# Two wide attentions: a second PSUM bank for the output, the softmax totals spread by DMA one step ahead, fp32r for the turning of the maxima, and both P V key tiles of a step issued together

## What was changed

- The output of P V gets two PSUM banks, used by even and odd steps in turn. Their room comes from the bank of the totals, which now shares 128 columns of the second score bank.
- The four spreading products and ScalarE's copy are gone. Eight DMAs on SyncE's queue copy the inverted totals, each from one row to 64 partitions. VectorE's multiplication into the context (`normalise`) moves from the even window into the next odd one, ahead of its last maxima. The output projection moves from the odd windows to the even ones.
- The small products that gather the totals move ahead of the turning of the maxima, and now wait for all maxima of the window before; the second score tile of that window waits for the reciprocal.
- The maxima and the identity that turns them are fp32r instead of fp32.
- Both key tiles' P V of a window stand together, ahead of the first transposed scores.
- The weights get three slots instead of two, and are loaded further ahead. The loop of windows is one longer at the end.

```diff
@@ -485,16 +485,16 @@
         to_rows = tmp("z_to_rows", [P, 2, 32])
-        nm = tmp("neg_max", [P, 2, Q])
+        nm = tmp("neg_max", [P, 2, Q], F32R)
+        ident_r = tmp("ident_r", [P, P], F32R)
         tick = tmp("tick", [P, 1])
         ctx_t = tmp("ctx_t", [P, S])
-        yg = core.h[:, 2 * S:3 * S].rearrange("p (q d) -> p q d", q=Q)
+        yg = core.h[:, 3 * S:4 * S].rearrange("p (q d) -> p q d", q=Q)
         rzb = core.h[:, 2 * S:3 * S]
-        more_sums = core.h[:, 0:S], core.h[:, 3 * S:4 * S]
+        more_sums = core.h[:, 0:S], core.h[:, S:2 * S]
         key_sums = lambda j: zs[:, j % 2, :] if j % 4 < 2 else more_sums[j % 2]
-        spread = core.h[:, S:2 * S].rearrange("p (q d) -> p q d", q=Q)
         s_ps, p_ps = psum("s_ps", [P, 2, S]), psum("p_ps", [P, 2, S])
-        qk_ps, o_ps, z_ps, y_ps = (psum(n, [P, S]) for n in ("qk_ps", "o_ps", "z_ps", "ya_ps"))
+        qk_ps, y_ps, o_ps = psum("qk_ps", [P, S]), psum("ya_ps", [P, S]), psum("o_ps", [P, 2, S])
 
         batch = lambda g: g // G
         in_batch = lambda g: g % G
@@ -503,37 +503,51 @@
         max_rows = lambda j: slice(other(j).start, other(j).start + Q)
-        turned = s_ps[0:Q, 1, 0:P]
+        turned, z_ps = s_ps[0:Q, 1, 0:P], s_ps[:, 1, P:2 * P]
...
-                    sp.dma_start(wq_s[:, g % 2, :], wq[in_batch(g), :, :]).then_inc(wslot[g % 2].sem, 16)
-                    sp.dma_start(wk_s[:, g % 2, :], wk[in_batch(g), :, :]).then_inc(wslot[g % 2].sem, 16)
-
-                load(0)
-                load(1)
+                    sp.dma_start(wq_s[:, g % WS, :], wq[in_batch(g), :, :]).then_inc(wslot[g % WS].sem, 16)
+                    sp.dma_start(wk_s[:, g % WS, :], wk[in_batch(g), :, :]).then_inc(wslot[g % WS].sem, 16)
+
+                def spread_totals(g):
+                    sp.wait_ge(*z_inverse(g + 1))
+                    if g:
+                        sp.wait_ge(*ctx_made(g))
+                    for c in range(Q):
+                        for h in range(2):
+                            row = 32 * c + 16 * h
+                            sp.dma_start(rzb[half(h), c * P:(c + 1) * P], rz[row:row + 1, :].unsqueeze(1).broadcast_to([1, DV, P]))\
+                              .then_inc(z_spread.sem, 16)
+
+                for g in range(WS):
+                    load(g)
                 sp.dma_start(wo_sb[:], wo.rearrange("g f n -> f g n")).then_inc(loaded.sem, 16)
                 sp.dma_start(bo_sb[:], bo.broadcast_to([P, P])).then_inc(loaded.sem, 16)
-                for g in range(2, NG):
-                    sp.wait_ge(*w_split(g - 1))
-                    load(g)
+                sp.wait_ge(*w_split(1))
+                load(3)
+                for g in range(NG):
+                    if g + 4 < NG:
+                        sp.wait_ge(*w_split(g + 2))
+                        load(g + 4)
+                    spread_totals(g)
 
...
@@ -570,19 +584,15 @@
-                pool.memset(spread, 0.0).then_inc(cleared.sem, 1)
+                pool.tensor_tensor(ident_r[:], core.ident[:], core.zeros[:, 0:P], ALU.add).then_inc(cleared.sem, 1)
                 pool.memset(to_rows[:], 0.0).then_inc(cleared.sem, 1)
                 pool.wait_ge(*cleared(2))
-                pool.affine_select(out=spread.rearrange("p q (h d) -> p q h d", h=2),
-                                   in_=spread.rearrange("p q (h d) -> p q h d", h=2), compare_op=ALU.not_equal, fill=1.0,
-                                   base=0, pattern=[[-32, Q], [-16, 2], [0, DV]], channel_multiplier=1)\
-                    .then_inc(cleared.sem, 1)
                 for h in range(2):
                     pool.memset(to_rows[:, h, h * 16:h * 16 + 16], 1.0).then_inc(cleared.sem, 1)
                 for m in (q_b, k_b):
...
@@ -619,6 +629,8 @@
                     if i == 1 and j:
 
                         pe.wait_ge(*max_placed(j))
+                        if j % 2 == 0 and j >= 4:
+                            pe.wait_ge(*z_inverse((j - 4) // 2 + 1))
                     if j or i >= 2:
                         pe.wait_ge(*neg_max(j * Q + i - 1))
                     mm = pe.matmul(s_ps[:, i % 2, 0:keys(i)], q_st[:, j % QR, i * P:(i + 1) * P], k_a[:, j % 4, 0:keys(i)],
@@ -631,7 +643,7 @@
                 def turn_max(j):
 
                     pe.wait_ge(*neg_max((j + 1) * Q))
-                    pe.matmul(turned, nm[:, j % 2, :], core.ident[:], start=True, stop=True).then_inc(max_turned.sem, 1)
+                    pe.matmul(turned, nm[:, j % 2, :], ident_r[:], start=True, stop=True).then_inc(max_turned.sem, 1)
 
                 def scores_t(j, i):
                     if j or i >= 2:
@@ -646,13 +658,13 @@
 
                 def times_v(g, c):
 
-                    if c == 0:
-                        pe.wait_ge(*ctx_made(g))
+                    if c == 0 and g >= 2:
+                        pe.wait_ge(*ctx_made(g - 1))
                     pe.wait_ge(*(masked(2 * g + 2) if causal else probs((2 * g + 1) * Q + c + 1)))
                     for h in range(2):
                         j = 2 * g + h
                         f = (in_batch(g) * 2 + h) * DV
-                        mm = pe.matmul(o_ps[half(h), seen(c)], core.v[:, batch(g) * Q + c, f:f + DV], pt[:, j % 4, c, seen(c)],
+                        mm = pe.matmul(o_ps[half(h), g % 2, seen(c)], core.v[:, batch(g) * Q + c, f:f + DV], pt[:, j % 4, c, seen(c)],
                                        start=c == 0, stop=c == Q - 1, skip_group_check=True)
                     if c == Q - 1:
                         mm.then_inc(o_full.sem, 1)
@@ -660,18 +672,13 @@
                 def totals(g):
 
                     pe.wait_ge(*z_summed(2 * g + 2))
-                    pe.wait_ge(*ctx_made(g))
+                    pe.wait_ge(*z_inverse(g))
+                    pe.wait_ge(*neg_max(min(2 * g + 4, NJ) * Q))
                     for h in range(2):
                         for c in range(Q):
-                            mm = pe.matmul(z_ps[32 * c:32 * c + 32, 0:P], to_rows[:, h, :], key_sums(2 * g + h)[:, c * P:(c + 1) * P],
+                            mm = pe.matmul(z_ps[32 * c:32 * c + 32, :], to_rows[:, h, :], key_sums(2 * g + h)[:, c * P:(c + 1) * P],
                                            start=h == 0, stop=h == 1, tile_position=(0, 32 * c), skip_group_check=True)
                     mm.then_inc(z_full.sem, 1)
-
-                def spread_totals(g):
-                    pe.wait_ge(*z_inverse(g + 1))
-                    for c in range(Q):
-                        mm = pe.matmul(z_ps[:, c * P:(c + 1) * P], spread[:, c, :], rz[:], start=True, stop=True)
-                    mm.then_inc(z_spread.sem, 1)
 
                 def project_out(g):
                     pe.wait_ge(*ctx_made(g + 1))
@@ -691,43 +698,41 @@
                     has_t = 1 <= j <= NJ
                     if j < NJ:
                         scores(j, 0)
+                    if has_v and chunk:
+                        totals(g)
                     if has_t:
                         turn_max(j - 1)
                     if has_v:
                         times_v(g, chunk)
+                        times_v(g, chunk + 1)
                     if has_t:
                         scores_t(j - 1, 0)
                     if j < NJ:
                         scores(j, 1)
-                    if has_v and chunk:
-                        totals(g)
                     if has_t:
                         scores_t(j - 1, 1)
                     if j < NJ:
                         scores(j, 2)
-                    if has_v:
-                        times_v(g, chunk + 1)
                     if has_t:
                         scores_t(j - 1, 2)
-                    if has_v and chunk:
-                        spread_totals(g)
                     if j < NJ:
                         scores(j, 3)
                     if has_t:
                         scores_t(j - 1, 3)
                     if j % 2:
-                        if j >= 5:
-                            project_out((j - 5) // 2)
                         if (j + 3) // 2 < NG:
                             project((j + 3) // 2, 0, k_made(j + 3))
-                    elif j // 2 + 1 < NG:
-                        project(j // 2 + 1, 1, q_made(j + 4))
+                    else:
+                        if j >= 6:
+                            project_out((j - 6) // 2)
+                        if j // 2 + 1 < NG:
+                            project(j // 2 + 1, 1, q_made(j + 4))
 
                 project(0, 0, None)
                 project(0, 1, q_made(2))
                 project(1, 0, k_made(2))
                 pe.wait_ge(*loaded(32))
-                for j in range(NJ + 4):
+                for j in range(NJ + 5):
                     window(j)
 
             @block.scalar
@@ -749,14 +754,6 @@
                         act.wait_ge(*o_full((j - 4) // 2 + 1))
                         act.wait_ge(*z_summed(j - 3))
```

(58 more changed lines are left out.)

## The computation

```python
def attn(x, Wq, Wk, Wv, Wo, bo):          # x: (4, 512, 128), after the layer norm
    b, s, _ = x.shape
    q = (x @ Wq).reshape(b, s, 16, 64)    # the same for k and v
    scores = jnp.einsum('bqhd,bkhd->bhqk', q, k) * 64 ** -0.5
    # layer 3 only: scores = where(causal, scores, -inf)
    attn = jax.nn.softmax(scores, axis=-1)
    out = jnp.einsum('bhqk,bkhd->bqhd', attn, v).reshape(b, s, 1024)
    return out @ Wo + bo
```

## The kernel as it stood

| | |
|---|---|
| Time, median of 3 runs | 2638.87 us (2635.08 to 2639.13) |
| The profiled execution | 2632.71 us, span 2630.7 us |
| TensorE (PE) busy, whole span | 2164.1 us (82%) |
| VectorE (DVE) busy, whole span | 1781.1 us (68%) |
| ScalarE (ACT) busy, whole span | 1305.8 us (50%) |
| GpSimd (POOL) busy, whole span | 1035.3 us (39%) |
| 200 to 400 us, within the first attention | PE 194.40, DVE 141.42, ACT 126.25, POOL 120.25 us busy of 200.00; granted clock 1.00 |
| 2100 to 2200 us, within the causal attention | PE 95.06, DVE 69.31, ACT 62.41, POOL 64.35 us busy of 100.00; granted clock 1.00 |

### Profiler output for the unedited kernel

One profiled execution on the slowest core, in us unless ns is written; L12 is line 12 of the kernel. 1 busy time (PEld: TensorE's weight loads), 2 busy tenths in 40 slices (PEclk: granted clock), 3 DMA queues, 4 the chain that ended last, 5 costly groups with the idle time before them and its releaser, 6 DMA issues. The chain is left out here.

```text
span 2630.7 us, 38426 instructions
## 1 busy us (share of the span) xinstructions
PE 2164.1 (82%) x11900; PEld 1523.2 (58%) x11900; DVE 1781.1 (68%) x3566; ACT 1305.8 (50%) x2392; POOL 1035.3 (39%) x1853
## 2 busy tenths in 40 slices
PE   6699999995998799999599996489769999996052
PEld 5355555553776488888467774268546666665051
DVE  3476777665998477777499995569746766663333
ACT  3466666653787344444355554345546666653030
POOL 0566565652221433333122210034146666661415
PEclk8799999996999799999699997689879999996586
DMA  3000000001110000000121100034100000000072
GB/s 112 24 9 9 11 9 9 9 1 66 65 56 9 8 5 4 4 4 1 42 69 54 34 17 3 4 120 150 61 21 11 11 11 11 11 4 1 30 210 65
DMA packets 81289, 88.94 MB, mean 34 GB/s; under 512 B 16028, under 2 KB 64727, under 8 KB 80983
## 3 DMA queue, kind: packets, MB, share of 16 engines
q1 hardware_dynamic: 77816, 78.79, 9.6%
q0 software_dynamic: 3328, 8.33, 1.0%
HBM read 75.34 MB, written 11.80 MB: 33 GB/s over the span
## 5 line engine op out<-in xcount | busy, mean ns | idle before, releaser
L751 ACT ACTIVATE probs_t<-p_ps 128x512 f32<-128x512 f32 (+3 forms) x512 | 264.6, 518 | 215.2 <-PE p_ps L644 198.4
L802 DVE TENSOR_REDUCE neg_max<-s_ps 128x1 f32<-128x512 f32 (+3 forms) x512 | 295.7, 578 | 57.2 <-PE s_ps L627 32.1
L1872 DVE TENSOR_TENSOR a_low_e<-weighed_e,a_high_e 128x512 fp32r<-128x512 f32 (+1 forms) x324 | 269.5, 832 | 0.3
L655 PE MATMUL o_ps<-probs_t,v 128*64 128x512 f32 (+3 forms) x1024 | 234.8, 537 | 3.3 <-POOL probs_t L546 2.4
L79 PE MATMUL up_ps<-h_high_e,w_high_e 128*128 128x512 f32 (+1 forms) x520 | 209.6, 403 | 19.4 <-DVE h_low_e L1896 19.2
L1813 ACT CAST a_high_e<-weighed_e 128x512 fp32r<-128x512 f32 (+1 forms) x324 | 199.2, 615 | 51.6 <-DVE weighed_e L1867 50.1
L640 PE MATMUL p_ps<-q_parts,k_parts_a 128*128 128x512 f32 (+3 forms) x512 | 224.3, 438 | 0.5 <-ACT probs_t L751 0.4
L1245 ACT ACTIVATE probs_t<-p_ps 128x512 f32<-128x512 f32 (+3 forms) x256 | 111.3, 437 | 218.9 <-PE p_ps L1109 218.9
L1599 POOL TENSOR_TENSOR w_high_e<-w_slot_e,zeros 128x256 fp32r<-128x256 f32 (+3 forms) x49 | 74.6, 1523 | 365.3 <-PE up_ps L81 213.1
L81 PE MATMUL up_ps<-h_high_e,w_low_e 128*128 128x512 f32 (+1 forms) x520 | 206.8, 398 | 0.0
L80 PE MATMUL up_ps<-h_low_e,w_high_e 128*128 128x512 f32 (+1 forms) x520 | 206.6, 397 | 0.0
(11 more groups left out here) (317 smaller groups left out, 5407.4 us busy)
## 6 DMA issues: line engine op xcount, KB each, us to landing
g_slot_e<-g_rows SPq DMA_DIRECT2D x66, 512.0 KB, 3.8
wq_slot<-l_wq SPq DMA_DIRECT2D x80, 64.0 KB, 1.8
slots_in<-zeros SPq DMA_DIRECT2D x8, 512.0 KB, 7.4
wk_slot<-l_wk SPq DMA_DIRECT2D x64, 64.0 KB, 2.0
w_slot_e<-l_w SPq DMA_DIRECT2D x16, 256.0 KB, 2.9
se_xb<-slots_in SPq DMA_DIRECT2D x16, 256.0 KB, 3.1
se_w<-l_w SPq DMA_DIRECT2D x16, 256.0 KB, 3.5
slots_out<-se_y POOLq DMA_DIRECT2D x16, 256.0 KB, 3.2
```

The source lines that it names most:

```text
L655: mm = pe.matmul(o_ps[half(h), seen(c)], core.v[:, batch(g) * Q + c, f:f + DV], pt[:, j % 4, c, seen(c)], start=c == 0, stop=c == Q - 1, s ...
L751: act.activation(pt[:, j % 4, i, seen(i)], p_ps[:, i % 2, seen(i)], ACT.Exp).then_inc(probs.sem, 1)
L802: dve.tensor_reduce(nm[:, j % 2, i:i + 1], s_ps[:, i % 2, 0:keys(i)], AX_X, ALU.max, negate=True)\
L1872: dve.tensor_tensor(a_lo[:, u % 4, :], a_f[:, u % 4, :], a_hi[:, u % 4, :].bitcast(F32), ALU.subtract)\
```

## Measured

The kernel now needs 1.5% less time.

The kernel takes 2599.24 us (median of 4 runs, 2595.11 to 2605.09) where the kernel before takes 2639.0 us: a ratio of 0.9848, 95% interval 0.9818 to 0.9879, some 40 us less. The profiled execution's span is 2594.3 us after 2630.7 us.

What follows compares the result with a forecast made beforehand. TensorE's order of work bounds both attentions; after the change VectorE limits the odd windows. A first-attention step becomes 7.1 + 0.6 + 6.6 = 14.3 us, saving 32 us, the causal attention 3 to 5 us: 2602 us, range 2562 to 2628.

Steps and rivals of the forecast that it cites:

- both attentions are bound by TensorE's order of work: Both attentions, 32 steps each: TensorE's order sets 15.32 us a first-attention step, 13.52 causal; were it still the limit, about 115 us gained.
- the four spreading products (0.8 us a step of 15.32): On TensorE: eight records of 1.05 us together, partly overlapped; removing them takes away about 0.8 us a step.
- the turning at 0.2 us each: Turning of the maxima on TensorE: the change takes perhaps 0.2 us from each.
- a P V burst's entry and exit at 0.3 us a window: On TensorE in each window: grouping saves one entry into and exit from a P V burst, about 0.3 us.
- VectorE becomes the limit of the odd windows: First attention's odd windows: 2.65 + 3.76 + 0.69 is 7.1 us until the next turning, then 0.6 us of unhidden gathering.
- the multiplication of 0.69 us stands in full in the chain: First attention's odd windows: VectorE's multiplication, ahead of the last maxima, adds 0.69 us before the next turning can begin.
- the gain of the causal attention is nearly all hidden: Causal step: shorter P V and scores, same full-width VectorE work; 13.4 instead of 13.52 us, 3 to 5 us in all.
- its even windows take 6.97 us and not 6.6: First attention's even window: loses spreading and waits, gains the output projection of 0.8 us; about 6.6 us forecast.
- no wait for the DMAs: Both attentions: the DMAs have most of a window of slack, so no wait for them is expected.
- 32 + 4 + 0 = 36 us: Forecast gains: first attention 32 us (1.0 us a step), causal attention 3 to 5 us, no wait for DMAs.

## Looking back

### Why the prediction came out right, and which steps of it did not

**The forecast and what came.** 2602 us with a range of 2562 to 2628 was forecast; 2599.24 us came. The direction, the size and the main mechanism were right. Three of its terms were off by 5 to 18 us each and nearly cancelled. "Windows" below is the time of an attention from its first placing of the maxima to its last, read from one trace of each kernel.

**Main cause, right: TensorE had work taken away that stood in its path.** The prediction said that both attentions are bound by TensorE's order of work, and that the four spreading products (0.8 us a step of 15.32) and the fp32 turnings were in it. With only those products put back the kernel took 2630.58 us, with only the turnings in fp32 again 2617.17 us, against 2599.24 us: 31 and 18 us, so each of the two carries a good part of the 40 us gained, and the products most of it. With P V split as before, putting both back costs 65 us (2631.35 against 2566.16 us). What is left of the change with these parts and the grouping undone (the second output bank, the moved steps, the DMAs, the third weight slot) is worth only 5 us (2631.35 against 2636.64 us for the kernel before, on one chip). The DMAs do what the products did; which of the other parts is needed for that, no run isolates. In the traces this rest made the windows 15.0 us shorter, 10.0 of them in the first attention. There TensorE had waited 10.3 us (27 times, from 130 to 550 us) for the last maxima of even windows, and no longer does, since VectorE's multiplication does not stand ahead of them any more; this reading comes from the traces and was not tried alone. The prediction put the turning at 0.2 us each and a P V burst's entry and exit at 0.3 us a window; put back, the turning cost 0.14 us each, and splitting P V again made the even window 0.15 us longer. On the products the Trainium skill bears, page "FP8 and Floating Point Precision", section TensorE Precision Notes: true fp32 is four passes through the array. By that rule 4 products of 128 columns are 2048 columns, which at one column a cycle and 2.4 GHz is an estimate of 0.85 us. The trace agrees within 5%: with the products put back, 0.81 us pass from their start to the next product's, at a granted clock of 1.00.

**Right: VectorE becomes the limit of the odd windows, and grouping P V is what makes it so.** The prediction put 7.1 us from the turning to the end of the chain over VectorE, and 0.6 us of gathering behind it. The trace has 7.09 us (304.00 to 311.09) and 0.57. TensorE waits in it for VectorE's low parts of the keys, 0.89 us in each odd window. With P V split again and all else changed the kernel took 2566.16 us, 33 us less than with it (29 by the ratios, 0.9739 and 0.9848; 35.6 in the windows): the odd window fell from 7.66 to 6.81 us. Alone on the kernel before, grouping made it 0.53% slower. So without the grouping the change is worth 69 us, and the grouping returned some 30 of them.

**Wrong step: the multiplication of 0.69 us stands in full in the chain.** The prediction added 3.76 us from the second score to the last maxima and 0.69 us for the multiplication ahead of them. The sum was right, but the multiplication is not what it hangs on, since the path has a parallel branch of nearly the same length: TensorE waits 0.89 us for the low parts of the keys before it may project, and projects and scores (some 1.2 us) while VectorE multiplies and takes the last maxima. Only 0.15 us of wait is left for these. Moved behind the last maxima, the multiplication freed 0.2 us a step and not 0.69: the kernel took 2586.21 us, 13 us less, and the windows of both attentions got 11.4 us shorter, where this step would have given 44 us. Its 0.69 us are the term that was mis-sized.

**Wrong step: the gain of the causal attention is nearly all hidden.** 3 to 5 us were forecast, 21.4 us came in its windows: a step takes 12.82 us, not 13.4. No sum over its own windows stood behind that term; it was argued from the sameness of VectorE's work. The runs show that the work taken away was in the path there as much as in the first attention: put back alone, the products made the causal windows 15.7 us longer (14.6 in the first attention) and the fp32 turning 7.1 us (10.8). The wait for the low parts of the keys, 0.86 us a step, took back a part of it and not nearly all. The first attention gave less than forecast, 26.6 us for 32, and its even windows take 6.97 us and not 6.6. Part of that is a wait that the prediction left out, 0.17 us in the record for the low parts of the queries; part are the savings at the turning and the burst, each smaller than forecast.

**Wrong step: no wait for the DMAs.** True of every step but the last two of each attention. There little or nothing is left to run beside them, and VectorE waits 7.2 us for eight DMAs of 32 KB each time, where the products and the copy made it wait 2.85 and 1.87 us in the first attention and 1.87 us twice in the causal one. The last output projection then takes 2.08 us instead of 1.16, at half the clock. The ends of the two attentions got 9.2 us longer together. The Trainium skill, page "DMA: Bandwidth & Descriptors", section Rules for kernel authors, says to issue a DMA early and wait late, so that its fixed cost overlaps, and that under 64 KB one pays mostly overhead. The trace agrees with the first: from 130 to 550 us no engine waits for these DMAs. At the ends, where there is little to overlap with, eight of 32 KB cost the 7.2 us.

**The cancelling.** Forecast were 32 + 4 + 0 = 36 us; the traces have 26.6 + 21.4 in the windows, 9.2 given back at the ends and 2.4 in places that no run isolated: 36.4 us. The right total is partly luck.

### What to carry to other kernels

Work taken from the engine that sets the pace pays only until the next engine's chain closes the window: ask, for every step that is moved or joined, which operation of the other engine it delays. Joining two bursts of P V saved 0.15 us in the even windows of the first attention and cost 0.85 us in the odd ones, because the second score tile, the start of VectorE's chain, stood behind it. A DMA's time that is hidden in a loop comes out at the loop's end: here twice each time the loop was left, for its last two steps.

### What the runs showed of the hardware that had not been expected

- Eight DMAs of 32 KB each (one row of 512 bytes to 64 partitions), issued one behind the other by one queue, kept VectorE waiting 7.14 to 7.18 us from the reciprocal's end, though the median of one from its issue to its landing is 2.7 us. Their issue alone took 4.94 us in the record:

```profile
568.84 4.94 SPq L523 DMA_DIRECT2D h_feat<-z_inverse  x8
```

- The eight records of the last output projection of the causal attention, behind that wait, took 2.08 us instead of 1.16. The granted clock from 2349 to 2352 us was 0.50, which is 1.2 GHz, after 7.54 us without work; before the change TensorE was without work for 1.40 us ahead of the same products, and the clock from 2390 to 2392.5 us was 0.96. The two rows, after and before:

```profile
2349.52 2.08 PE L688 MATMUL ya_ps<-wo_sb,ctx_t 128*128 128x128 f32 x8 [7.54 <-DVE ctx_t L816]
```

```profile
2390.62 1.16 PE L681 MATMUL ya_ps<-wo_sb,ctx_t 128*128 128x128 f32 x8 [1.40 <-DVE ctx_t L821]
```

- The same two parts cost less where TensorE waits anyway. Put back one at a time with P V grouped, products and fp32 turning made the windows 30.3 and 17.9 us longer, 48 us; put back together with P V split, where the first attention's projection does not wait, they made them 69 us longer.
